# Router logits as extra columns of the attention weights, an earlier first half of the routing, and shared and sorted expert units interleaved

### What is the reference?

```python
x = x + _layernorm(_L0_attn_ref(_layernorm(x), ...))   # softmax attention, 16 heads
x = x + _layernorm(_L0_ffn_ref(_layernorm(x), ...))    # softmax attention, then mixture of experts
x = x + _layernorm(_L1_attn_ref(_layernorm(x), ...))   # power attention with gates
x = x + _layernorm(_L1_ffn_ref(_layernorm(x), ...))    # experts chosen by capacity
```

```python
h = rmsnorm(X, norm1_w)
...
X = X + ctx @ wo
h2 = rmsnorm(X, norm2_w).reshape(B * S, d)
logits = h2 @ router_w                                  # 8 experts
probs = jax.nn.softmax(logits, axis=-1)
topw, topi = jax.lax.top_k(probs, TOP_K)                # 2 of 8
topw = jax.nn.softmax(topw, axis=-1)
combine = jnp.sum(jax.nn.one_hot(topi, N_EXPERTS, dtype=h2.dtype) * topw[..., None], axis=1)
shared = swiglu(h2, sh_gate, sh_up, sh_down)            # every token
...                                                     # spec: the chosen experts, weighted by combine
return X + moe_out
```

### What was edited?

The weight `wv` of the second layer gets 8 more columns, the router scaled by norm2's weight, and `wo` gets 8 more, which are `wo` times those. The value projection and the output projection so leave two parts of the router logits in their PSUM banks; ScalarE copies the first, and VectorE joins them with a ratio of the two norms, one small operation for each 128 tokens. The logits lack only the factor of the root mean square, which doesn't change the order of the experts and is multiplied in later, after the choice. The separate score multiplications (24 fp16 matmuls of 8 columns for each 1024 tokens) and their copies go away.

GpSimd now forms the root mean squares alone, by halving additions, in place of VectorE's reductions. The choice and the ranks of the first half are made by VectorE inside attention steps 25 and 26, in stages, and its 32 scatters are issued from step 26 on, in the last attention steps. The choice and the ranks of the second half stand at units 4 to 9, and its 32 scatters start with the expert stage. The tables' zeroing moves from the sync queue to GpSimd's queue. The 62 units are in a new order: 4 shared, 23 sorted, 6 shared, 23 sorted, 6 shared. Five of the eight blocks of results, not four, are gathered before the power attention; the additions begin at unit 37 (before: 48), the power attention's guests at unit 46 (before: 53), and ScalarE does the normalising product of each block in place of VectorE.

```diff
+        def spacing(t):
+            return D if t < NB else S
+
+        def spaced(name, t):
+            return bank(name)[:, 0:TC * spacing(t)].rearrange("p (c s) -> p c s", c=TC)
...
+                used = slice(0, 1 + 2 * kind)
+                pool.tensor_tensor(rs[:, used, :], ve[:, used, :], half[:, used, :], ALU.pow).then_inc(s_y, 1)
                 pool.wait_ge(s_y, 2 * t + 1)
                 reach(pool, full["T"], t)
                 if kind == 1:
+                    pool.tensor_tensor(ratio[:, b * TC:b * TC + TC], rs[:, 0, :], rs[:, 2, :], ALU.mult)
...
+            def route_weight():
+                pool.wait_ge(arriving.s_flat, 7 * 16)
+                pool.tensor_scalar(weights[1]["wv"][:, D:D + NE], arriving.route0[:], w["norm2"][:, 0:1], None, ALU.mult)\
+                    .then_inc(s_late, 1)
...
+                wide = spaced("V", t)
+                last = act.activation(Vx[:, t % 3, :, :, 0:DH], wide[:, :, 0:D].rearrange("p c (h d) -> p c h d", d=DH),
+                                      ACT.Copy)
+                if t >= NB:
+                    last = act.activation(lg[:, (t - NB) * TC:(t - NB) * TC + TC, :], wide[:, :, D:D + NE], ACT.Copy)
+                last.then_inc(free["V"], 1)
...
-                dve.tensor_tensor(xt, xt, ps, ALU.add).then_inc(free["PR"], 1)
+                dve.tensor_tensor(xt, xt, ps[:, :, 0:D], ALU.add)
+                reach(dve, free["V"], t + 1)
+                for c in range(TC):
+                    n = b * TC + c
+                    last = dve.scalar_tensor_tensor(lg[:, n, :], lg[:, n, :], ratio[:, n:n + 1], ps[:, c, D:D + NE],
+                                                    ALU.mult, ALU.add)
+                last.then_inc(free["PR"], 1)
...
-                    last = pe.matmul(bank("V")[:, c * D:(c + 1) * D], yT[:, c * P:(c + 1) * P],
+                    last = pe.matmul(spaced("V", t)[:, c, 0:D + NE * (t // NB)], yT[:, c * P:(c + 1) * P],
                                      weights[t // NB]["wv"][:], start=True, stop=True)
...
+        def route_tensor(pe, k, s_late):
+            if k == 0:
+                pe.wait_ge(arriving.s_flat, 7 * 16)
+                pe.transpose(turned[:, 4, 0:P], weights[1]["wo"][:, 0:D], cst[:, 0:P]).then_inc(s_turned, 1)
+            else:
+                pe.wait_ge(s_set, 12)
+                pe.wait_ge(s_late, 2)
+                pe.matmul(turned[:, 4, P:P + NE], wo_turned[:], weights[1]["wv"][:, D:D + NE], start=True, stop=True)\
+                  .then_inc(s_turned, 1)
...
+MOE_RUNS = (4, 6, 6)
...
+    ORDER = []
+    for h, run in enumerate(MOE_RUNS):
+        begun = sum(MOE_RUNS[:h])
+        ORDER += [("shared", i) for i in range(begun, begun + run)]
+        if h < NPART:
+            ORDER += [("sorted", s) for s in range(first_group[h], first_group[h + 1])]
+    at_shared = [ORDER.index(("shared", i)) for i in range(SHARED)]
+    at_sorted = [ORDER.index(("sorted", s)) for s in range(SORTED)]
+    TURNING = [(kind, i if kind == "sorted" else i // 2) for kind, i in ORDER if kind == "sorted" or i % 2 == 0]
+    TURNED = len(TURNING)
...
-        def squares(pool, b):
-            ready(pool, b)
-            reach(pool, s_ms, 2 * b - 1)
-            if b == 0:
-                pool.wait_ge(s_zero, 1)
-            pool.tensor_tensor(square, block_of(XB, b), block_of(XB, b), ALU.mult).then_inc(s_square, 1)
-
-        def in_root(pool, b):
-            pool.wait_ge(s_ms, 2 * b + 2)
-            reach(pool, s_y, 2 * b)
-            pool.tensor_tensor(irs[:], ms[:], half[:], ALU.pow).then_inc(s_y, 1)
 
         def scaled_rows(pool, b):
-            pool.wait_ge(s_y, 2 * b + 1)
-            for c in range(TB):
-                last = pool.tensor_scalar(y[:, b * TB + c, :], XB[:, b * TB + c, :], irs[:, c:c + 1], None, ALU.mult)
-            last.then_inc(s_y, 1)
+            lk = Link(pool, s_y, ROWS_OF, b)
+            pool.wait_ge(soft.free["PR"], NB + 2 * b + 2)
+            lk(pool.tensor_tensor(square, block_of(XB, b), block_of(XB, b), ALU.mult))
+            for width in (64, 32, 16, 8, 4, 2, 1):
+                lk(pool.tensor_tensor(square[:, :, 0:width], square[:, :, 0:width], square[:, :, width:2 * width], ALU.add))
+            lk(pool.tensor_scalar(ms[:], square[:, :, 0], MS_BY, EPS_RMS, ALU.mult, ALU.add))
+            lk(pool.tensor_tensor(irs[:, b * TB:(b + 1) * TB], ms[:], half[:], ALU.pow))
+            for c in range(b * TB, b * TB + TB):
+                last = pool.tensor_scalar(y[:, c, :], XB[:, c, :], irs[:, c:c + 1], None, ALU.mult)
+            lk.also(last)
+            assert lk.k == ROWS_OF
...
-        def score(pe, b):
-            pe.wait_ge(s_lo, b + 1)
-            for c in range(TB):
-                for k, (lw, lh) in enumerate(PAIRS):
-                    last = pe.matmul(front_bank(b)[:, c * NE:(c + 1) * NE], hTf[:, b % FRONT_RING, lh, c * P:(c + 1) * P],
-                                     router[:, lw, :], start=(k == 0), stop=(k == 2))
-            last.then_inc(s_score, 1)
...
-        TURNS, SCORES, COUNTS = {2: 4, 5: 5, 8: 6, 11: 7}, {4: 4, 7: 5, 10: 6, 13: 7}, {1: 0, 15: 1}
+        COUNTING = 7
...
-            squares(pool, LATE_Y)
-            moved(0, range(0, 4))
-            in_root(pool, LATE_Y)
-            moved(0, range(4, 2 * len(tiles[0])))
-            moved(1, range(2 * len(tiles[1])))
+            scaled_rows(pool, NBLK - 1)
+            for k in range(2 * len(tiles[1])):
+                scatter(pool, 1, k)
             for k in range(7):
                 guests["fixed", k]()
-            for b in range(4):
+            for b in range(first_block[1]):
                 for k in range(2 * TB):
                     gather(pool, b, k)
+                    if k == 6 and b >= 1:
+                        out_root(pool, b - 1)
                     guests.get(("gather", b, k), nobody)()
-                    if k == 3 and b >= 1:
+            guests["end"]()
...
+        def norm_rows(act, b):
+            act.wait_ge(s_l, LN_OF * b + 2 * TB + 2)
+            for c in range(TB):
+                last = act.activation(tmp[:, c, :], XB[:, b * TB + c, :], ACT.Identity, bias=nm[:, c:c + 1],
+                                      scale=rs[:, c:c + 1])
+            last.then_inc(s_tmp, 1)
...
+        PICKED = 12
+        choosing, ranking = {}, {}
+
+        def choose(dve, h, stage):
 
             n = len(tiles[h])
             c8 = [P, n, NE]
...
                 return ap.unsqueeze(2).to_broadcast(c8)
 
             pri = cst[:, C_PRI:C_PRI + NE].unsqueeze(1).to_broadcast(c8)
-            lk = Link(dve, s_route, CHOSEN, h)
             mine = lg[:, tiles[h].start:tiles[h].stop, :]
             m0, m1, best = m[:, 0, 0:n], m[:, 1, 0:n], one[:, 0:n]
-            p, q, s = pr[:, 0:n, :], p2[:, 0:n, :], sc[:, 0:n, :]
-            dve.wait_ge(s_lg, first_block[h + 1])
-            if h >= 1:
-                dve.wait_ge(s_tanh, 2 * h)
-            lk(dve.tensor_reduce(m0, mine, AX.X, ALU.max))
-            lk(dve.tensor_tensor(p, mine, wide(m0), ALU.subtract))
-            lk(dve.scalar_tensor_tensor(s, p, 0.0, pri, ALU.is_equal, ALU.mult))
-            lk(dve.tensor_reduce(best, s, AX.X, ALU.max))
-            lk(dve.tensor_tensor(sel[:, 0, 0:n, :], s, wide(best), ALU.is_equal))
-            lk(dve.scalar_tensor_tensor(flat(q), flat(sel[:, 0, 0:n, :]), MASKED, flat(p), ALU.mult, ALU.add))
-            lk(dve.tensor_reduce(m1, q, AX.X, ALU.max))
-            lk(dve.tensor_tensor(s, q, wide(m1), ALU.is_equal))
-            lk(dve.tensor_tensor(s, s, pri, ALU.mult))
-            lk(dve.tensor_reduce(best, s, AX.X, ALU.max))
-            lk(dve.tensor_tensor(sel[:, 1, 0:n, :], s, wide(best), ALU.is_equal))
-            lk(dve.tensor_tensor(chosen_of(h)[:, 0:n, :], sel[:, 0, 0:n, :], sel[:, 1, 0:n, :], ALU.add))
-            assert lk.k == CHOSEN
-
-        def rank(dve, h):
+            p, q, s, picks = pr[h][:], p2[:, 0:n, :], sc[:, 0:n, :], sel[h]
+            if stage == 0:
+                lk = choosing[h] = Link(dve, s_route, CHOSEN, h)
+                dve.wait_ge(soft.free["PR"], NB + 2 * first_block[h + 1])
...
+                dve.wait_ge(s_y, ROWS_OF * first_block[h + 1] - 1)
+                lk(dve.tensor_tensor(p, p, wide(irs[:, tiles[h].start:tiles[h].stop]), ALU.mult))
+                assert lk.k == CHOSEN
...
+        CHOOSING, RANKING = (4, 4, 5, 8), (8, 8, 9, 9)
+        WEIGHING = {11: (0, 0), 12: (0, 1), 14: (0, 2), 19: (1, 0), 20: (1, 1), 22: (1, 2)}
...
+        def load_place(s):
+            h, j = group(s)
+            earliest = 0 if h == 0 else at_sorted[first_group[h] - 1] + 3
+            return max(earliest, at_sorted[s] - 5)
+
         def sync(sp, guests):
-            for s in range(5):
-                load(sp, s)
-            for n in range(SHARED, UNITS):
-                if n - 3 >= SHARED:
-                    store(sp, n - 3 - SHARED)
-                if n - SHARED + 5 < SORTED:
-                    load(sp, n - SHARED + 5)
```

(133 more changed lines are left out.)

549 lines of the change are left out of this document (252 added, 297 removed).

### What did one profiled run look like?

The page is one execution under the profiler, slowest core; times in us unless marked ns, Lnnn a source line. Parts: engine busy times, 40 slices in busy tenths (PEclk is TensorE's granted clock), DMA queues, the critical chain, the costliest instruction groups (busy, mean ns, idle before and its releaser), DMA issues. The chain is left out here.

```text
span 1176.7 us, 30894 instructions
## 1 busy us (share of the span) xinstructions
PE 1030.3 (88%) x10524; PEld 615.7 (52%) x10524; DVE 887.7 (75%) x2262; ACT 757.2 (64%) x1638; POOL 644.3 (55%) x707
## 2 busy tenths in 40 slices
PE   4899998999999999885899889888989999938975
PEld 2344444444444444474699765555555566524752
DVE  3899998898898899674544767988888889874223
ACT  1688887888887778831355356757767689733314
POOL 3244444455344444156473647978877678725763
PEclk9999999999999999998899887967777699966998
DMA  5112222212222211001354331111121011132217
GB/s 125 33 47 57 56 56 56 55 52 56 56 56 55 57 43 32 13 24 55 108 149 133 101 86 30 54 51 43 48 61 30 22 47 45 46 133 68 53 61 202
DMA packets 116022, 75.23 MB, mean 64 GB/s; under 512 B 21335, under 2 KB 108064, under 8 KB 115872
## 3 DMA queue, kind: packets, MB, share of 16 engines
q1 hardware_dynamic: 109296, 60.71, 19.1%
q0 software_dynamic: 5888, 12.10, 3.6%
q10 hardware_dynamic: 688, 0.46, 0.1%
HBM read 26.75 MB, written 26.51 MB: 45 GB/s over the span
## 5 line engine op out<-in xcount | busy, mean ns | idle before, releaser
L621 DVE TENSOR_REDUCE mxsS<-scoreS 128x2 f32<-128x512 f32 x512 | 328.6, 685 | 45.7 <-PE scoreS L760 41.2
L509 ACT ACTIVATE PTS<-stS 128x512 f32<-128x512 f32 x512 | 283.5, 592 | 65.8 <-PE stS L764 65.1
L975 POOL TENSOR_TENSOR PTP<-PTP,EP 128x512 f32<-128x512 f32 x128 | 164.7, 1293 | 69.8 <-ACT PTP L1204 68.8
L760 PE MATMUL scoreS<-QK 31*128 31x256 f16 x1024 | 171.3, 280 | 33.5 <-DVE mxsS L621 14.8
L764 PE MATMUL stS<-QK 32*128 32x256 f16 x1024 | 167.9, 277 | 0.9 <-ACT PTS L509 0.9
L685 PE MATMUL pvS<-PTS,Vx 128*32 128x256 f32 x2048 | 140.3, 392 | 0.4
L1396 DVE TENSOR_SCALAR AP<-score_psP 128x768 int32<-128x768 int32 x128 | 121.7, 951 | 21.6 <-PE score_psP L1555 20.6
L1204 ACT ACTIVATE PTP<-AP,epsP 128x768 f32<-128x768 f32 x128 | 119.0, 930 | 25.0 <-DVE AP L1396 24.4
L760 PEld LDWEIGHTS scoreS<-QK 31*128 31x128 f16 x1024 | 53.7, 93 | 154.3 <-DVE mxsS L621 96.3
L382 POOL TENSOR_TENSOR rsS<-veS,halfS 128x2 f32<-128x2 f32 (+1 forms) x32 | 28.0, 874 | 190.2 <-DVE veS L589 103.7
L1216 ACT ACTIVATE EP<-decay_psP 128x512 f32<-128x512 f32 x128 | 75.9, 593 | 49.6 <-PE decay_psP L1537 47.8
(11 more groups left out here) (389 smaller groups left out, 2356.8 us busy)
## 6 DMA issues: line engine op xcount, KB each, us to landing
QK<-HLS SPq DMA_DIRECT2D x384, 32.0 KB, 1.9
QK<-HLP SPq DMA_DIRECT2D x192, 32.0 KB
gsin<-sorted SPq DMA_DIRECT2D x46, 128.0 KB
mixed<-gob SPq DMA_DIRECT2D x46, 128.0 KB, 1.9
sorted<-ggot SPq DMA_DIRECT2D x22, 256.0 KB, 2.4
expert_outputs<-tzero SPq DMA_DIRECT2D x8, 512.0 KB
cgot<-expert_outputs SPq DMA_DIRECT2D x16, 256.0 KB, 5.3
tokens<-XB SPq DMA_DIRECT2D x16, 128.0 KB, 3.1
```

Source lines behind the costliest of these rows:

```text
L509: act.activation(PT[:, n % NPT, :], st_ps[:, (NS * t + n) % 3, :], ACT.Exp, scale=SCALE).then_inc(s_exp, 1)
L621: dve.tensor_reduce(mxs[:, u // 4, :, at], score_ps[:, n % 2, :].rearrange("p (c s) -> p c s", c=TC), AX.X, ALU.max).then_inc(s_max, 1)
L760: scored = pe.matmul(score_ps[:, k, cols], QK[part, new, g, 0, rows], QK[part, new, g, 1, :], start=True, stop=True)
L975: eng.tensor_tensor(w, w, E[:, n % NE, :], ALU.mult).then_inc(s_wd if n % NU in MULT_BY_DVE else s_wp, 1)
```

### How fast was the old version?

| | us |
|---|---|
| time, median of 3 runs | 1183.83 |
| lowest and highest | 1175.76, 1192.58 |
| the profiled execution: its time | 1178.53 |
| the profiled execution: its span | 1176.7 |
| PE busy | 1030.3 (88%) |
| DVE busy | 887.7 (75%) |
| ACT busy | 757.2 (64%) |
| POOL busy | 644.3 (55%) |
| granted TensorE clock, mean | 0.906 |

### What happened to the run time?

New time over old: 0.9844, so faster.

The changed kernel takes 1164.75 us (median of 4 runs, 1158.39 to 1166.83) beside 1183.99 us of the kernel before (4 runs on the same chip). The ratio is 0.9844, with a 95% interval of 0.9809 to 0.9880: 1.6% faster, some 18 us. The profiled execution has a span of 1163.4 us, 13.3 less than the one of before.

What follows compares the result with a forecast made beforehand. TensorE was taken to set the expert stage's time, with VectorE and TensorE nearly full in attention. Minus 16, minus 5, minus 3 and plus 4 give minus 20, another 2 makes 1183.8 minus 22: 1162 us, range 1143 to 1182.

Steps and rivals of the forecast that it cites:

- The hole at the first sorted unit: Expert stage, about 545 to 565 us: TensorE's 13.5 us hole closes, with some 2.5 us of slow restart: minus 16.
- Attention, plus 4: Attention stage: small operations add about 13 us to VectorE, removed work takes 8 to 9 away, ScalarE's copies mostly hide.
- The score products, minus 3: The router's score matmuls and their waits, removed by the change, were to give back perhaps 3 us.
- The end of the expert stage, minus 5: From 660 us: earlier additions, six last shared units and ScalarE's product give back TensorE idle time and some slow start.
- The power attention, minus 2: Inside the power attention: the additions now leave VectorE freer, another 2 us less.
- The way to a slower kernel: Last 16 attention steps break by 2.5 us each and guests stall TensorE: 1208 us; slower by over 2% had chance 0.05.

### Why was the prediction right in its sum and wrong in two of its terms?

The forecast was 1162 us (1143 to 1182), and 1164.75 was measured. The direction and the sum held, the sum in part by luck: the largest single gain has no term in it, and the loss in the last attention steps, 17 us, was put at 4. For attention, the place where the stages meet, the expert stage and the power attention the terms were plus 4, minus 3, minus 21 (16 for the hole at the first sorted unit and 5 for the stage's end) and minus 2; the two profiled executions differ there by plus 6.9, minus 3.5, minus 16.5 and minus 0.5.

**The main cause.** The larger part of the gain comes from the 24 zeroing transfers' leaving the sync queue. The kernel before with only them moved took 1169.3 us beside 1186.1, a ratio of 0.9878. The changed kernel with only them moved back took 1174.8 us, a ratio of 0.9939 where the change has 0.9844, and the two intervals don't touch. That is some 14 us by the first pair and 11 by the second, of 18 in all; from end to end of the intervals the second leaves 3 to 19 us. All the rest of the change is worth 0.6%, some 7 us, and its parts pull against each other. Beside the kernel before with only the transfers moved it costs 17 us in the last seven attention steps (114.3 us, not 97.4), and wins 4 us where the stages meet and 18.6 us in the expert stage.

In that rest the early scatters can't be left out. With the first half's 32 put back to the start of the expert stage, and all else as changed, the kernel took 1186.5 us, nothing won at all: TensorE waited 31.6 us for the first sorted rows. These 22 us are the price of late scatters in the new order of units, with four shared units ahead of the first sorted one; the kernel before had 16 and a wait of 11.9 us. Early scatters with the old order weren't tried, nor were the logits' columns, GpSimd's root mean squares, ScalarE's product and the fifth early block each by itself.

**The hole at the first sorted unit: it closed, for a reason that was loose.** The prediction said that 13.5 us of idle time would close and 2.5 of a slow restart with it, minus 16. From 546 to 559 us TensorE was busy 0.8 of 13 us in the kernel before, and that has gone. The stretch from the first down product to the power attention's first score got shorter by 16.5 us, but that is a net figure: VectorE's choice of the second half, ahead of additions that TensorE needed, made two new waits (4.4 us together), and another of 7.7 us stands at the stage's end. The prediction said that the loads waited because the scatters of both halves followed each other. The trace of the kernel before has the first half's 32 scatters alone from 514.6 to 555.9 us, the first sorted load at 557.2, and the second half's from 569.6 on. It was the first half's own 41 us of issue. The Trainium skill ("PSUM — Partial Sum Buffer", section "Engine vs sequencer instructions") says that GpSimd's queue is strictly first in, first out; the traces agree, here and in two of the new waits below, of 8.0 and 7.7 us. The cover by six shared units between the halves was no part of it: with ten shared units first and none between, no load was waited for in the trace, and the time ratio was the same.

**Attention, plus 4: wrong as it was made up.** The term counted VectorE's small operations only. The last attention step starts 6.9 us later than before, and that is the sum of large parts. The first is a gain that the prediction didn't have, as it didn't weigh the zeroing's move at all: minus 6.7 us by step 24, and with the transfers alone moved minus 9.9 by the last step. On the sync engine each piece's issue took 0.48 us right ahead of the small transfer of negated maxima that TensorE waits for in each step. TensorE's wait for it was 14.4 us in the kernel before and 5.0 in the changed one, and behind one wait of 1.5 us the granted clock was 0.50 for 5 us. Against it stands the loss of 17 us in the last seven steps, told above. With the choice and the ranks in these steps but the scatters taken out they took 9.3 us more than without either, more than twice the term; one step took 19.3 us from root to root, where 14 to 15 are usual. The scatters add 7.6 us, nearly all in one wait of 8.0 us for GpSimd, and for them the prediction had no term. The view that was missing was GpSimd's time in a single step: a mean of 12.7 us busy in 29 leaves room, but eight scatters of 1.26 us, 8 us of rows and 4.8 us for the root and the normalised rows are 22.9 us, in a step of 14 us; the step took 22.8. To spare that step its scatters won nothing: the wait went, the last scatter came 11 us later (505.1, not 494.1), a wait of 4.1 us for the first sorted load came, and the time was 1170.6 us at the same ratio as the change.

**The score products, minus 3: about right, not tried alone.** From the last attention step to the first down product it is 3.5 us less than before, and their time isn't separated from what else left that place.

**The end of the expert stage, minus 5: the gain was given back.** The loss of 4.4 in 10 us that the kernel before had near the end (TensorE busy 5.6 of 10) has nothing like it up to 667 us, but the change opened another hole behind it. In all, TensorE was idle for 11.3 us from 575 us to the power attention before, and for 11.8 from 530 us on now. With five blocks gathered early, the first gather of the fifth waits 20.1 us on GpSimd for the last sorted store; the root of the block before stood behind it, VectorE waited 11.0 us for the root, and TensorE 7.7 for VectorE. With that one root placed ahead of the gather the power attention started 8.1 us earlier and TensorE's wait was 0.6 us. That kernel took 1157.6 us; by the ratios (0.9808, the change 0.9844) it is 4 us faster, with intervals that overlap.

**The power attention, minus 2: not shown.** From its first to its last score it took 324.8 us before and 324.3 after. It is no stage to read 2 us from: with the same code it took 315.5 us where only the zeroing was moved, and 315.5 to 332.6 us over all eight profiled executions.

**The way to a slower kernel didn't happen.** It had a loss of 2.5 us in each of the last 16 attention steps. (16 times 2.5 us on the forecast give 1202 us; the other 6 us up to its 1208 have no row behind them.) The joins of logits, two of 0.2 us on VectorE in each step, begin at 294.7 us, and the choice at 395.2. The seven steps from 291.9 to 389.3 us took 13.9 us each, the same as in the kernel before with only the zeroing moved.

### What carries over to other kernels?

Look at what stands ahead of a small, waited-for operation in its engine's order, issues of background transfers too: 0.48 us of issue in each of 24 steps were the larger part of the measured gain here, and one root behind a gather that itself waited held the next stage back by 8 us in the trace. Work that is moved to an engine with idle time must fit into the single step where it lands, so add up that engine's instructions of one step, with the gaps between them, and not its mean share. Where such an engine is full up to a deadline, moving its work within that time removes the wait and leaves the end where it was.

### What did the runs show of the hardware that wasn't expected?

- An indirect scatter of 128 rows takes GpSimd 0.96 us, and the next follows after 0.30 us more, so 32 of them take 41 us. It is the issue that limits: in 10 us of it, with the other engines at 0.00 busy, GpSimd was busy 7.56 us and the DMA share was 0.14.
- A zeroing transfer of 256 KB held the sync engine for 0.48 us before the next could be issued. The next, of 4 KB, then reached TensorE in 2.00 us from its own issue (median of 16 waits in the kernel before), and in 1.90 us without the large one ahead (10 waits); the changed kernel gave 2.05 and 1.82 us.
- A wait can cost more than its length: after one of 1.50 us in attention, 16 products took 1.94 us, not 1.07, and the granted clock was 0.50, the lower of its two levels (1.2 and 2.4 GHz), from 203.8 to 209 us. After a wait of 0.94 us at the same place of another execution they took 1.07.
- The same power attention took 315.5 to 332.6 us in eight profiled executions, TensorE being busy at granted clocks between 0.57 and 1.00 in it by stretches of 30 us. Differences of some us elsewhere are better read from the starts of the stages than from the end of one trace.
